# Spacing the embedding gathers of a click-rate model: extra fills, one landing at a time, and a later gate

## The chip, the cores and the metric

One core of one Trainium2 chip runs the whole program. The metric is the device time of one execution in microseconds (us), the median of several runs. PE is TensorE, DVE is VectorE, ACT is ScalarE, POOL is GpSimd, SP is the queue that issues the plain DMAs.

## The reference

For a batch of 512 the kernel looks up 26 embeddings of 64 values each, takes all pairwise products of fields, and feeds everything to a two-layer network. All is float32.

```
sparse_embed = emb_tables[field_idx[None, :], x_sparse]      # 512 x 26 x 64
z = sparse_embed.reshape(B, 26 * 64)
gram = einsum('bik,bjk->bij', sparse_embed, sparse_embed)
inner = gram[:, iu, ju]                                      # 325 pairs
dnn_in = concatenate([x_dense, z, inner], axis=-1)           # 13 + 1664 + 325 = 2002
h = relu(dnn_in @ w1 + b1)                                   # w1: 2002 x 2002
out = sigmoid(h @ w2 + b2)
```

## The kernel before, in words

**Tiles.** The batch is cut into four batch tiles (bt 0 to 3) of 128 rows. The 26 fields lie in seven field groups: six of four fields (0 to 5) and one, called LAST (6), of two. `w1` is cut into 16 row tiles (13 for the embeddings, 3 for the pair products and the dense part) and two column halves, 32 pieces that are loaded twice: once for bt 0 and 1 (phase A) and once for bt 2 and 3 (phases B1 and B2, one column half each). A "product" is one piece times one batch tile: every factor is split into a high and a low part, so a product is six matmuls of about 500 columns each, two chunks by three.

**Gathers.** An "arrival" is one (bt, group) pair: 28 of them, in the order of `ARRIVALS`. Arrivals 0 to 13 are bt 0 and 1, arrivals 14 and 15 are group LAST of bt 2 and 3, and 16 to 27 are groups 0 to 5 of bt 2 and 3 in turn. POOL issues each as indirect DMAs of 128 rows of 64 values (L819): two for group LAST, four for any other group, 104 in all. Numbered from 0, gathers 48 to 51 are arrival 13, 52 to 55 are arrivals 14 and 15, 56 to 59 are arrival 16, and 60 to 63 arrival 17. They land in a ring of five buffers `E`. From gather 4 on, POOL writes a small fill (`pace`, 64 values per partition, L827) behind each gather and waits for it before the next. POOL also waits, ahead of arrival k, until arrival k-5 was turned, and ahead of arrival 16 (`PAUSE`) until four gram rounds are done (`RESUME`), that is, all pair products of bt 0 and 1.

**What becomes of an arrival.** DVE transposes it ("turn", L942), ACT makes the high part (`x_hi`, L869), DVE the low part (`x_lo`, L955), and PE's products of that (bt, group) wait for it. ACT and DVE also copy it into `ET`, from which PE makes the gram rounds (L1035, 64 small matmuls each). Four rounds serve bt 0 and 1 (two each), four more serve bt 2 and 3 together. ACT and DVE copy a round's results into `G` (L887, L973), SP stores and reads them back into `x_in`, and the products of the three inner tiles follow. Rounds 5 to 7 write the same PSUM banks as the round ahead, so each waits for that round's copies. The end of the kernel is the drain of the last cells and a sigmoid.

**The order.** ACT, DVE, PE and SP each follow a list that `make_orders()` writes out when the program is built. It steps through all work with built-in costs and arrival times: the function `gather()` inside it says when each gather is issued (1.50 us apart) and lands. PE takes the earliest ready step among the next `AHEAD = 6` steps of `make_todo()`, so while a product's arrival is not there, later products can be put ahead of it; it never looks past a gram round that is in `HELD` (those that go on a round already begun):

```
for s in left[:AHEAD]:
    near += [s] if s[0] != "gram" or all(x[0] != "gram" for x in near) else []
    if s[0] == "gram" and s[1] in HELD:
        break
```

In the second half `make_todo()` lists the B1 products of one group (bt 2, then bt 3) and then the B2 products of a group two places earlier, and at the end, behind the B1 products of group 5, B2 products with the four gram rounds among them: two products of group 3 for bt 2, round 4, two for bt 3, round 5, and so on. Weight pieces come in a fixed order of rank through rings of five raw and seven split buffers.

Of the kernel before, what the change touches and what calls it, by code (L numbers as in the profile page):

```python
# [8 lines left out]
F32 = mybir.dt.float32  # L9
# [4 lines left out]
P = 128  # L14
# [46 lines left out]
ER = 5  # L61
PACE = 64
# [7 lines left out]
PATIENCE = 0.5  # L70
ET_REST = 0.13
LOOK = 0.5
PAUSE, RESUME = 16, 4
SOON = 4
GROUPS = P // 4
PER_BANK = 8
ROUNDS = GROUPS // PER_BANK

# [102 lines left out]
def gate_of(m):  # L181

    return SOON + 1 + 2 * (m - BEHIND)

# [29 lines left out]
def make_orders():  # L214
# [32 lines left out]
    pool_at, queue_at = 3.6, 0.0  # L247
# [5 lines left out]
    e_landed, g_issued = [], []  # L253
# [11 lines left out]
    def gather():  # L265

        nonlocal pool_at
        while len(e_landed) < len(ARRIVALS):
            k = len(e_landed)
            if k >= ER:  # L270
                if ("turn", k - ER) not in done:
                    return
                pool_at = max(pool_at, done["turn", k - ER] + HOP)
            if k == PAUSE:
                if ("gram", RESUME - 1) not in done:
                    return
                pool_at = max(pool_at, done["gram", RESUME - 1] + HOP)
            for _ in range(GROUP_GATHERS[ARRIVALS[k][1]]):
                pool_at += 1.25 if k < 2 else 1.50
                g_issued.append(pool_at)  # L280
            e_landed.append(pool_at + (1.3 if k < 2 else 1.9))

    def all_done(things):

        if any(x not in done for x in things):
            return None
        return max([done[x] for x in things], default=0.0)
# [18 lines left out]
    def update():  # L306

        nonlocal next_hi
        gather()
        while len(w_landed) < len(pieces):  # L310
            m = len(w_landed)
# [180 lines left out]
    while left or ready["act"] or ready["dve"]:  # L492
        engine = min(clock, key=lambda e: clock[e])
        others = min(clock[e] for e in clock if e != engine)
        if engine == "pe":
# [11 lines left out]
            _, at, best = min(soon)  # L507
# [19 lines left out]
        if near:  # L527
            at = min(ready[engine][op] for op in near)
# [8 lines left out]


ORDERS, USED, _ = make_orders()
ACT_OPS, DVE_OPS, PE_OPS, SP_OPS = [ORDERS[e] for e in ("act", "dve", "pe", "sp")]  # L540
RANK = {n: m for m, n in enumerate(USED)}
# [66 lines left out]
def build(nc, dense_t, idx, base, emb, w1, w2, b2, out, gram_dram):  # L608
    with ExitStack() as ctx:
        def sb(name, shape, dt):  # L610
            return ctx.enter_context(nc.sbuf_tensor(name, shape, dt))

        def sem(name):
            return ctx.enter_context(nc.semaphore(name))
# [4 lines left out]
        row_idx = sb("row_idx", [P, N_GATHERS], U32)  # L619
        ones = sb("ones", [P, P], F32)  # L620
        pace = sb("pace", [P, PACE], F32)
        warm = sb("warm", [P, 1], F32)
        E = sb("E", [P, ER, 4, K], F32)
        T = sb("T", [P, 2, WIDE, 2, P], F32)
        T6 = sb("T6", [P, 2, 2, 2, Q], F32)
        X24 = sb("X24", [P, 2, P], F32)
        ET = sb("ET", [P, GROUPS // 2, 4, Q, 2], F32)
        G = sb("G", [P, FIELDS, P], F32)
# [22 lines left out]
        dense_landed = sem("dense_landed")  # L651
        ones_ready = sem("ones_ready")
        paced = sem("paced")
        table_ready = sem("table_ready")
        et_pad_ready = sem("et_pad_ready")
        ones_row_ready = sem("ones_row_ready")
        e_landed = [sem(f"e_landed{n}") for n in range(ER)]
# [59 lines left out]
        def et_copy(bt, part, i, h, half):  # L717
# [6 lines left out]
            else:  # L724
                to = ET[64 * half + Q * h:64 * half + Q * h + Q, GROUPS // 4 * r:GROUPS // 4 * (r + 1)]
                s = slice(Q // 2 * half, Q // 2 * (half + 1))
# [10 lines left out]
        def gram_operand(bt, group):  # L737

            if bt in SPLIT:
                half, n = divmod(group, GROUPS // 2)  # L740
                return ET[64 * half:64 * half + 64, GROUPS // 4 * bt + n // 2, :, :, n % 2]
            return ET[64 * (bt % 2):64 * (bt % 2) + 64, group // 2, :, :, group % 2]
# [17 lines left out]
        def _(sp):  # L760
            sp.dma_start(x_idx[:, 0:SOON], idx[:, 0:SOON]).then_inc(first_idx_landed, 16)
            sp.dma_start(x_idx[:, SOON:N_GATHERS], idx[:, SOON:N_GATHERS]).then_inc(idx_landed, 16)
            for op in SP_OPS:
                if op[0] == "load":
# [4 lines left out]
                    elif BEHIND <= m < GATED:  # L769
                        sp.wait_ge(paced, gate_of(m) - SOON + 1)  # L770
                    if m >= RAW:
# [35 lines left out]
        @block.gpsimd  # L807
        def _(pool):
            nc.gpsimd.memset(ones[:], 1.0).then_inc(ones_ready, 1)
            nc.gpsimd.memset(ET[:, :, :, FIELDS:Q, :], 0.0).then_inc(et_pad_ready, 1)  # L810
            pool.wait_ge(idx_ready, 1)
            at = 0
            for k, (bt, g) in enumerate(ARRIVALS):
                if k >= ER:
                    pool.wait_ge(turned, k - ER + 1)  # L815
                if k == PAUSE:
                    pool.wait_ge(gram_done, RESUME)
                for j in range(GROUP_GATHERS[g]):
                    nc.gpsimd.indirect_dma_start(  # L819
                        out=E[:, k % ER, j, :], out_offset=None, in_=emb_rows,  # L820
                        in_offset=bass.IndirectOffsetOnAxis(ap=row_idx[:, at:at + 1], axis=0))\
                      .then_inc(e_landed[k % ER], 16)
                    at += 1
                    if at == SOON:
                        pool.wait_ge(idx_ready, 2)
                    if at > SOON:
                        nc.gpsimd.memset(pace[:], 0.0).then_inc(paced, 1)  # L827
                        pool.wait_ge(paced, at - SOON)

        @block.scalar  # L830
        def _(act):
# [306 lines left out]
```

## Time and profile before

| | |
|---|---|
| median of 3 runs | 217.09 us (214.1 to 218.66) |
| the profiled execution, its own time | 216.38 us |
| its span in the trace | 214.2 us |
| granted clock of TensorE | 0.997 |
| PE, DVE, ACT, POOL busy, share of the span | 94%, 69%, 61%, 60% |
| DMA moved | 39.00 MB, mean 182 GB/s |

The span runs from the first to the last instruction of the profiled execution; its own time is 2.2 us more than its span. The runs differ among themselves by some 2%. Busy shares are means over stages with different limits: at which moment PE waits, and for what, says more.

### The profile page before, as it was taken

What the parts mean: (1) busy time and instruction counts of PE and PEld (TensorE: products, weight loads), DVE (VectorE), ACT (ScalarE), POOL (GpSimd) and SP (SyncE); (2) the same over time, 40 slices, a digit from 0 to 9 for tenths busy, and PEclk for the clock granted to TensorE, in tenths of its full rate; (3) what the DMA queues carried; (4) which work ended last, traced back from release to release, by engine and by line L of the source; (5) the groups of instructions that cost most, each with busy time, mean ns of one, the idle gap of its engine ahead of it and who ended that gap; (6) DMA issues with size and microseconds to landing.
All of it is one profiled execution on the core that took longest, in us unless ns stands there. A gap on an engine that the chain in (4) does not pass through costs nothing.

```text
span 214.2 us, 3900 instructions
## 1 busy us (share of the span) xinstructions
PE 200.4 (94%) x1340; PEld 161.1 (75%) x1340; DVE 147.0 (69%) x345; ACT 129.6 (61%) x258; POOL 127.8 (60%) x210
## 2 busy tenths in 40 slices
PE   8879998997898999999999899898989999999994
PEld 8746886886686888777887688686868888787882
DVE  3569709586836858869379886885597868673473
ACT  2657515496928949977348635995696848442201
POOL 5788887887787788018878878888887300000000
PEclk9999999999999999999999999999999999999998
DMA  5676999976484822335987575687886655023100
GB/s 163 201 206 205 340 347 285 328 238 220 125 296 118 250 92 40 105 67 149 302 267 218 170 224 161 202 293 239 275 259 188 202 177 166 35 34 63 32 0 0
DMA packets 15388, 39.00 MB, mean 182 GB/s; under 512 B 3881, under 2 KB 5281, under 8 KB 15369
## 3 DMA queue, kind: packets, MB, share of 16 engines
q1 hardware_dynamic: 11688, 35.27, 51.4%
q0 software_dynamic: 3328, 3.41, 7.4%
q8 instruction: 10, 0.16, 0.3%
q10 hardware_dynamic: 353, 0.08, 0.2%
q14 instruction: 9, 0.07, 0.2%
HBM read 37.71 MB, written 0.69 MB: 179 GB/s over the span
## 4 chain that ended last, share of the span: by engine, by line
PE 41%; POOL 38%; issue 9%; DMA 5%; DVE 4%; ACT 2%; POOLq 0%; DVEq 0%; ACTq 0%
PE slot L1062 36%; POOL E L819 33%; POOL pace L827 5%; DMA E<-emb,row_idx 4%; PE slot L1035 4%; DVE G L973 1%; ACT w_hi L843 1%; DMA x_idx<-idx 1%; DVE x_lo L955 1%; DVE slot L999 1%; ACT x_hi L869 0%; DVE T L942 0%; DVE ET L960 0%; ACT result L898 0%; POOLq L815 0%
## 5 line engine op out<-in xcount | busy, mean ns | idle before, releaser
L819 POOL DMA_INDIRECT E<-emb,row_idx x104 | 110.0, 1057 | 39.7 <-POOL pace L827 26.5
L1062 PE MATMUL slot<-w_hi,x_hi 128*128 128x500 f32 (+6 forms) x256 | 102.3, 400 | 9.2 <-DVE x_lo L955 7.7
L1062 PE MATMUL slot<-w_lo,x_hi 128*128 128x500 f32 (+6 forms) x256 | 99.8, 390 | 0.0
L1062 PE MATMUL slot<-w_hi,x_lo 128*128 128x500 f32 (+6 forms) x256 | 99.6, 389 | 0.0
L925 DVE TENSOR_TENSOR w_lo<-w_raw,w_hi 128x500 fp32r<-128x500 f32 (+6 forms) x128 | 80.0, 670 | 16.1 <-ACT w_hi L843 15.7
L843 ACT CAST w_hi<-w_raw 128x1000 fp32r<-128x1000 f32 (+6 forms) x64 | 65.2, 1029 | 26.8 <-PE slot L1062 15.1
L1062 PEld LDWEIGHTS slot<-w_hi,x_hi 128*128 128x128 f32 (+3 forms) x256 | 48.2, 188 | 24.1 <-DVE x_lo L955 12.2
L1062 PEld LDWEIGHTS slot<-w_hi,x_lo 128*128 128x128 f32 (+3 forms) x256 | 48.3, 189 | 9.9
L1062 PEld LDWEIGHTS slot<-w_lo,x_hi 128*128 128x128 f32 (+3 forms) x256 | 48.4, 189 | 9.2 <-issue 0.2
L874 ACT COPY ET<-T 32x128 f32<-32x128 f32 (+4 forms) x90 | 32.5, 362 | 2.1
L942 DVE STREAM_TRANSPOSE T<-E 128x256 f32<-128x256 f32 x24 | 10.6, 443 | 19.6 <-DMA E<-emb,row_idx 19.5
L869 ACT CAST x_hi<-T 128x256 fp32r<-128x256 f32 x24 | 9.7, 405 | 20.3 <-DVE T L942 20.1
L827 POOL MEMSET pace<- 128x64 f32 x100 | 16.7, 167 | 0.1
L973 DVE COPY G<-slot 26x208 f32<-26x208 f32 x31 | 11.5, 370 | 5.4 <-PE slot L1035 4.4
L960 DVE COPY ET<-T 32x128 f32<-32x128 f32 (+3 forms) x54 | 13.6, 251 | 1.6
L887 ACT COPY G<-slot 26x208 f32<-26x208 f32 x33 | 10.7, 324 | 5.7 <-PE slot L1035 4.8
L955 DVE TENSOR_TENSOR x_lo<-T,x_hi 128x256 fp32r<-128x256 f32 x24 | 10.2, 424 | 3.4 <-ACT x_hi L869 3.3
L999 DVE SCALAR_TENSOR_TENSOR slot<-slot,w_all 128x500 f32<-128x500 f32 (+1 forms) x16 | 10.7, 692 | 2.2 <-PE slot L1062 2.1
L1035 PEld LDWEIGHTS slot<-ET 64*64 64x64 f32 x512 | 8.5, 135 | 3.4 <-issue 2.1
L1035 PE MATMUL slot<-ET 64*64 64x52 f32 x512 | 9.4, 221 | 0.5 <-DVE G L973 0.5
L955 DVE TENSOR_TENSOR x_lo<-x_in,x_hi 117x128 fp32r<-117x128 f32 (+2 forms) x12 | 3.4, 287 | 8.4 <-ACT x_hi L861 8.4
L861 ACT CAST x_hi<-x_in 117x128 fp32r<-117x128 f32 (+2 forms) x12 | 3.4, 297 | 9.3 <-DMA x_in<-gram_dram 4.7
(33 smaller groups left out, 48.4 us busy)
## 6 DMA issues: line engine op xcount, KB each, us to landing
w_raw<-w SPq DMA_DIRECT2D x32, 501.0 KB, 4.7
w_raw<-w SPq DMA_DIRECT2D x32, 500.0 KB, 4.4
E<-emb,row_idx POOLq DMA_INDIRECT x104, 3.9
w_all<-w SPq DMA_DIRECT2D x1, 1001.0 KB
gram_dram<-G SPq DMA_DIRECT2D x8, 84.5 KB
x_in<-gram_dram SPq DMA_DIRECT2D x8, 42.0 KB
x_in<-G SPq DMA_DIRECT2D x4, 58.5 KB
x_in<-G SPq DMA_DIRECT2D x4, 19.5 KB
```

Of the source, the lines that this page charges most:

```text
L819: nc.gpsimd.indirect_dma_start(out=E[:, k % ER, j, :], out_offset=None, in_=emb_rows, in_offset=bass.IndirectOffsetOnAxis(ap=row_idx[:, at ...
L827: nc.gpsimd.memset(pace[:], 0.0).then_inc(paced, 1)
L843: nc.scalar.copy(w_parts(m)[0], w_source(m)).then_inc(w_hi_ready, 1)
L874: nc.scalar.copy(*et_copy(bt, part, i, h, half)).then_inc(et_by_act, 1)
L887: nc.scalar.copy(gram_place(bt % 2, s, rnd), gram_view(bt, s, b)).then_inc(g_copied_act, 1)
L925: nc.vector.tensor_tensor(lo[:, cols], w_source(m)[:, cols], hi[:, cols].bitcast(F32), ALU.subtract)\
L955: nc.vector.tensor_tensor(lo, src, hi.bitcast(F32), ALU.subtract).then_inc(x_split, 1)
L960: nc.vector.tensor_copy(*et_copy(bt, part, i, h, half)).then_inc(et_by_dve, 1)
L973: nc.vector.tensor_copy(gram_place(bt % 2, s, rnd), gram_view(bt, s, b)).then_inc(g_copied_dve, 1)
L999: nc.vector.scalar_tensor_tensor(out=acc, in0=acc, scalar=0.0, in1=w2_all[:, at:at + width], op0=ALU.max, op1=ALU.mult, accum_out=parts[:, ...
L1035: last = nc.tensor.matmul(slot[AUX[bt]][64 * c:64 * c + 64, at:at + 2 * FIELDS], e.rearrange("k s f -> k (s f)"), e[:, :, 0:FIELDS], start ...
L1062: last = nc.tensor.matmul(slot[s][:, q * BANK:q * BANK + CHUNKS[h][q][1]], x, w[:, cols], start=(first and m == 0), stop=(end and m == 2))
```

## The change

Behind each of the arrivals 8 to 13 POOL writes three more fills, into a tile `eased` of its own, and waits for them. The gathers of arrivals 14, 15 and 16 lose their `pace` fills; ahead of each one POOL waits until the gather before has landed. The wait for the fourth gram round moves from arrival 16 to arrival 17. `gather()` of the planner is told the same: 2.60 us for each gather of arrivals 14 to 16, and 0.5 us more behind arrivals 8 to 13; so the written-out lists of ACT, DVE, PE and SP may come out in another order.

```diff
-PAUSE, RESUME = 16, 4
+SLOW = (14, 17)
+PAUSE, RESUME = 17, 4
 SOON = 4
+EASED, EASE = (8, 14), 3
...
             for _ in range(GROUP_GATHERS[ARRIVALS[k][1]]):
-                pool_at += 1.25 if k < 2 else 1.50
+                pool_at += 1.25 if k < 2 else 2.60 if k in range(*SLOW) else 1.50
                 g_issued.append(pool_at)
             e_landed.append(pool_at + (1.3 if k < 2 else 1.9))
+            pool_at += 0.5 if k in range(*EASED) else 0.0
...
+        eased = sb("eased", [P, EASE, PACE], F32)
...
-            at = 0
+            at, fills = 0, 0
+            landed = [0] * ER
             for k, (bt, g) in enumerate(ARRIVALS):
                 if k >= ER:
                     pool.wait_ge(turned, k - ER + 1)
                 if k == PAUSE:
                     pool.wait_ge(gram_done, RESUME)
                 for j in range(GROUP_GATHERS[g]):
+                    if k in range(*SLOW):
+                        before = k if j else k - 1
+                        pool.wait_ge(e_landed[before % ER], landed[before % ER])
+                    landed[k % ER] += 16
                     nc.gpsimd.indirect_dma_start(
                         out=E[:, k % ER, j, :], out_offset=None, in_=emb_rows,
...
-                    if at > SOON:
+                    if at > SOON and k not in range(*SLOW):
+                        fills += 1
                         nc.gpsimd.memset(pace[:], 0.0).then_inc(paced, 1)
-                        pool.wait_ge(paced, at - SOON)
+                        pool.wait_ge(paced, fills)
+                if k in range(*EASED):
+                    for n in range(EASE):
+                        nc.gpsimd.memset(eased[:, n], 0.0).then_inc(eased_by, 1)
+                    pool.wait_ge(eased_by, EASE * (k - EASED[0] + 1))
```

## Rows read from the trace of the kernel before

**Rows 1.** Who waited for whom, PE only: us in total, times, longest.

```profile
PE slot L1062 <- DVE x_lo L955: 7.7, 10, 1.4
```

**Rows 2.** Timeline of PE: its four waits after 100 us (start, us, what, idle before).

```profile
118.84 0.50 PE L1062 MATMUL slot<-w_hi,x_hi 128*128 128x500 f32 x1 [1.38 <-DVE x_lo L955]
...
134.78 0.49 PE L1062 MATMUL slot<-w_hi,x_hi 128*128 128x500 f32 x1 [0.62 <-DVE x_lo L955]
148.19 0.49 PE L1062 MATMUL slot<-w_hi,x_hi 128*128 128x500 f32 x1 [0.86 <-DVE x_lo L955]
...
160.03 0.50 PE L1062 MATMUL slot<-w_hi,x_hi 128*128 128x500 f32 x1 [0.65 <-DVE x_lo L955]
```

**Rows 3.** The chain that ended last, 95 to 176 us (start, us, what).

```profile
95.75 0.95 POOL E L819
...
154.73 3.88 DMA E<-emb,row_idx
...
160.03 15.31 PE slot L1062 x66
```

**Rows 4.** Timeline of POOL: two early fills; gathers 51, 52, 56, 60 and 103.

```profile
0.31 0.10 POOL L1131 MEMSET const-bfloat16-1.0<- 128x1 bf16 x1
0.34 0.10 POOL L1131 MEMSET const-uint8-127<- 128x1 uint8 x1
...
78.98 0.95 POOL L819 DMA_INDIRECT E<-emb,row_idx  x1 [0.27 <-POOL pace L827]
79.93 0.17 POOL L827 MEMSET pace<- 128x64 f32 x1
80.36 0.95 POOL L819 DMA_INDIRECT E<-emb,row_idx  x1 [0.27 <-POOL pace L827]
...
95.75 0.95 POOL L819 DMA_INDIRECT E<-emb,row_idx  x1 [10.11 <-PE slot L1035]
...
101.88 0.95 POOL L819 DMA_INDIRECT E<-emb,row_idx  x1 [0.27 <-POOL pace L827]
...
166.97 0.95 POOL L819 DMA_INDIRECT E<-emb,row_idx  x1 [0.27 <-POOL pace L827]
```

**Rows 5.** Tile E, issue to landing, in windows around 79, 80.4 and 107 us.

```profile
DMA to landing us min/median/max: 2.8/2.8/2.8
...
DMA to landing us min/median/max: 2.6/2.7/2.7
...
DMA to landing us min/median/max: 3.1/4.1/4.1
```

**Rows 6.** Timeline of DVE: turns of arrivals 12, 13, 16; last low part.

```profile
78.06 0.45 DVE L942 STREAM_TRANSPOSE T<-E 128x256 f32<-128x256 f32 x1
...
84.17 0.45 DVE L942 STREAM_TRANSPOSE T<-E 128x256 f32<-128x256 f32 x1
...
104.71 0.45 DVE L942 STREAM_TRANSPOSE T<-E 128x256 f32<-128x256 f32 x1 [1.53 <-DMA E<-emb,row_idx]
...
170.52 0.41 DVE L955 TENSOR_TENSOR x_lo<-T,x_hi 128x256 fp32r<-128x256 f32 x1
```

**Rows 7.** Timeline of PE: gram rounds 2, 3, 4 and 5.

```profile
90.76 1.18 PE L1035 MATMUL slot<-ET 64*64 64x52 f32 x64
...
93.75 1.18 PE L1035 MATMUL slot<-ET 64*64 64x52 f32 x64 [0.26 <-DVE G L973]
...
175.27 1.18 PE L1035 MATMUL slot<-ET 64*64 64x52 f32 x64
...
179.31 1.18 PE L1035 MATMUL slot<-ET 64*64 64x52 f32 x64
```

**Rows 8.** Busy time by stretch: from:to, length, engines, PEclk, DMA share, GB/s.

```profile
78.00:95.00 17.00, 16.74 (x308) 13.41 (x308) 12.65 (x40) 13.58 (x37) 6.28 (x12) 1.00 0.28 63
95.00:102.00 7.00, 6.77 (x29) 5.25 (x30) 6.88 (x16) 5.26 (x12) 5.16 (x9) 1.00 0.60 139
102.00:115.00 13.00, 13.00 (x59) 10.80 (x58) 8.11 (x20) 6.63 (x13) 10.68 (x18) 1.00 0.80 267
```

More of the change, by code:

```diff
@@ L653, in build @@
         paced = sem("paced")
+        eased_by = sem("eased_by")
         table_ready = sem("table_ready")
```

## The prediction

> **What bounds the kernel now.** I read four views in this order. First who waited for whom: PE is the engine whose idle time counts, and nearly all of it is spent waiting for a low part of the embeddings, 7.7 us in ten waits [rows 1]. Then the timeline of PE, for where these waits lie: ahead of 100 us PE starves little; behind 100 us it stops four times, for 1.38, 0.62, 0.86 and 0.65 us, 3.51 us in all [rows 2]. Then the chain of waits, for what ends last in that stretch: from 95.75 us on it runs along POOL's gathers, not along PE, until the last stop at 160.03 us, from where PE needs no arrival that is late [rows 3]. Last POOL's own timeline: gathers 0 to 55 run without a break until the pause, POOL then sits idle for 10.11 us until the fourth gram round is done, and from gather 60 at 101.88 us to gather 103 at 166.97 us it needs 65.09 us for 43 steps, 1.51 us each [rows 4]. A pair of arrivals is eight gathers, 12.1 us. PE's work for a pair is eight products. The last stretch of the chain on PE is 66 matmuls in 15.31 us [rows 3], eleven products of 1.39 us, so eight are 11.1 us. PE is thus faster than the gathers in the second half, and the time at which gather 60 is issued sets when the last arrival is there. This is the quantity to follow.
>
> **The change part by part.**
>
> Fills behind arrivals 8 to 13. A fill of this size is busy 0.17 us [rows 4]. Three in a row are 0.51 us if they go one by one; the early constant fills follow each other at 0.03 us [rows 4], which would make three 0.17 + 0.06 = 0.23 us, and a hop of the semaphore on each would make 0.6 us. I take 0.5 us, since these fills write 64 values as the row of 0.17 us does, and the constant fills one. Five such groups lie ahead of the last gather of arrival 13, which moves from 78.98 to 81.5 us (80.2 to 82.0). The sixth runs while POOL waits for that gather's landing, and costs nothing. What hides the five: the turns of arrivals 12 and 13 begin at 78.06 and 84.17 us without waiting for a DMA [rows 6]; gather 51 lands 2.8 us behind its issue [rows 5], at 81.8 us, so arrival 13 has 2.4 us in hand against a slip of 2.5. Arrivals 8 to 12 slip less. I cost this at nothing for PE in the first half, and at up to 0.5 us if DVE's place in line is reached sooner; since the second half waits for POOL anyway, such a slip of PE would be swallowed there.
>
> Gathers 52 to 59 one landing at a time. Now the step is a landing instead of 1.4 us. In the quiet stretch up to 95 us (DMA share 0.28, 63 GB/s [rows 8]) a gather lands 2.7 us behind its issue [rows 5]; behind 102 us (share 0.80, 267 GB/s [rows 8]) the same takes 4.1 us [rows 5], and gather 59, issued 1.97 us ahead of gather 60, let the turn of arrival 16 wait until 104.71 us [rows 4, 6], some 4.8 us. So: gather 52 at 81.5 + 2.7 = 84.2 us; four steps at 2.7 take it to gather 56 at 95.0 us. Steps 56 to 58 lie in the stretch where the weight loads come back (share 0.60 [rows 8]); I take the mean of 2.7 and 4.1, 3.4 us, three times: gather 59 at 105.2 us. It is followed by gather 60 without a fill, 0.95 + 0.27 us later [rows 4]: 106.4 us.
>
> Behind POOL's waits nothing else is queued but its own later gathers and fills; the queue of SP is not passed, because the loads that wait for `paced` belong to the first gathers, whose fills stay. DVE stands in its list at the turn of arrival 16 until gather 59 has landed, now near 109 us in place of 104.7, and split weights are queued behind that turn. That costs only PE time that the later arrivals would cost anyway.
>
> The gate. The fourth gram round ends near 95 us; POOL reaches arrival 17 only at 106.4 us. The wait is passed at once. So what the change takes out, 10.11 us of pause [rows 4], it puts back as eight landings, and more: gather 60 slips from 101.88 to 106.4 us, by 4.6 us.
>
> The Trainium skill weighs here too (DMA: Bandwidth & Descriptors, the section on the anatomy of one DMA on the SWDGE path): some 2.0 us fixed plus the bytes over 436 GB/s. For 32 KB that is an estimate of 2.1 us, below the 2.7 us of the quiet row and far below 4.1. With 2.1 a step gather 60 would come near 99.5 us and the sum would be a gain. The trace does not agree: the rows decide for 2.7 and more.
>
> What PE makes of a slip of 4.6 us. With the order of before, PE would end 4.6 us less what is in hand later. But the planner is told the slip (2.60 us a gather, and the eased arrivals), and its window of six steps lets B2 products go ahead of a B1 product whose arrival is not there. I follow it to the last arrival. Its low part ended at 170.93 us [rows 6] and now does at 175.5. The two products that need it take 2.8 us, with 0.1 us for a restart: round 4 begins at 178.4 us, where it began at 175.27 [rows 7]. The two B2 products that stood between rounds 4 and 5 have by then been done while PE waited. Round 5 must wait for the copies of round 4, and PE may look past no such round. Rounds 2 and 3 show the copies' price with one product between: 93.75 - 90.76 = 2.99 us from start to start, with PE idle at the end [rows 7]. So round 5 begins at 181.35 us, against 179.31: 2.0 us later. From round 5 to the end the work is the same. In general the time moves by the slip of gather 60 less 2.6 us.
>
> **The sum.** Fills +2.5, waits for landing in place of the pause +2.1, work done ahead -2.6: **+2.0 us**. The profiled execution took 216.38 us (its span 214.2 and 2.2 around it): 218.4. The median of the runs shown is 0.7 us above it, so I give 219.1 us on its scale, +0.9%. With all landings at 2.6 us and the cheapest fills (gather 51 at 80.2, gather 60 near 102.2), the slip is 0.4 us and the time moves by -2.2: 214.9. With the dearest fills, 3.0 us quiet steps (2.7 and the 0.27 us that an issue needs) and 4.8 us loaded ones, gather 60 is at 112.5 us: +8, 225.
>
> **The rivals.**
>
> Slower, by loaded landings. The three steps of arrival 16 run into the weight loads. If each takes 4.8 us as gather 59 did, gather 60 is at 81.5 + 2.7 + 10.8 + 14.4 + 1.2 = 110.6 us, the slip 8.7 us and the time +6.1: 223.2. For it speaks the last landing of arrival 16 [rows 6]; against it that four gathers were in flight there, and now one. It decides over 2% (4.3 us, a slip of 6.9) when the three steps together exceed 12.5 us, 4.2 us each.
>
> Faster, by short landings. If a landing step is under 2.4 us, also beside the loads, gather 60 (81.5 + 8 steps + 1.2) comes ahead of 101.88 us, and the earlier it comes the more of PE's four stops goes. All four are 3.51 us, with 0.1 for each restart -3.9 us, 213.2; that takes steps of 2.0 us (eight of them 0.4 us shorter put gather 60 3.2 us earlier). The Trainium skill's fit, above, would put the step in between. Against it speaks that not one landing of the quiet stretch is under 2.6 us [rows 5]. It can hardly pass 2%, since PE has no more than these stops to give back in the second half.
>
> No effect. The planner's new order hides the whole slip: more products than two are taken ahead, or the gram rounds come to lie otherwise and cost no wait for copies (1.8 us less). Then 217 us. The limit of six steps and the ring of seven split buffers speak against more.
>
> **Chances.** Forecast, +0 to +4.3: 0.5. Loaded landings: 0.28. Short landings: 0.12. Planner hides it: 0.1. A measurement of this kernel tells about 2% from no change, as its runs lie 2% apart. Faster by over 2%: 0.05, from the upper end of the short landings and a fall of PE's waits ahead of 100 us that I don't see. Slower by over 2%: 0.28. Within: 0.67. The range, 215.0 to 223.5, reaches from the cheapest fills and landings to just over the loaded ones.
>
> **What would show it.** Gather 52 near 84 us, gather 56 near 95, gather 60 near 106 and no wait for a gram round ahead of it: if gather 60 comes before 102 us, the step on landings is wrong. PE's stops between 120 and 175 us should be shorter than the slip, with B2 products ahead of B1 ones, rounds 4 and 5 next to each other with a wait for copies of nearly 2 us. If PE stops for `w_lo` there, the rings are the bound and I am too low. If the stops behind 100 us are gone, the short landings hold. Wrong altogether would be a difference that arises ahead of gather 52.

## The result, and the profile after

The change made the kernel slower: 228.11 us median of 10 runs against 217.68 us of 10, 10.4 us more; the ratio is 1.0529 with a 95% interval of 1.0451 to 1.0607, some 11.5 us. All ratios here use only the runs within 1.5% of their kernel's fastest, which leaves two runs each of e2, e8 and e10 below and leaves out the profiled executions of e2, e6, e8, e9 and e10. Forecast was 219.1 us, range 215.0 to 223.5. The profiled execution took 229.51 us, with a span of 227.6 us against 214.2 and a mean granted clock of 0.97 against 0.997.

The timeline of POOL shows the cause first. These rows are gathers 51, 52, 58, 59, 60 and 103; they answer to [rows 4].

```profile
81.42 0.95 POOL L830 DMA_INDIRECT E<-emb,row_idx  x1 [0.27 <-POOL pace L839]
82.66 0.34 POOL L843 MEMSET eased<- 128x64 f32 x3
84.71 1.27 POOL L830 DMA_INDIRECT E<-emb,row_idx  x1 [1.71 <-DMA E<-emb,row_idx]
...
108.24 0.94 POOL L830 DMA_INDIRECT E<-emb,row_idx  x1 [4.12 <-DMA E<-emb,row_idx]
112.87 0.94 POOL L830 DMA_INDIRECT E<-emb,row_idx  x1 [3.69 <-DMA E<-emb,row_idx]
114.12 0.94 POOL L830 DMA_INDIRECT E<-emb,row_idx  x1 [0.30 <-issue]
...
178.45 1.08 POOL L830 DMA_INDIRECT E<-emb,row_idx  x1 [0.27 <-POOL pace L839]
```

The chain that ended last follows the same gathers (start, us, what: a DMA row is a gather from its issue to its landing, here gathers 52 to 57, and an issue row what passes until the next one starts).

```profile
84.71 4.04 DMA E<-emb,row_idx
...
89.01 2.66 DMA E<-emb,row_idx
...
91.72 0.72 issue
92.44 2.64 DMA E<-emb,row_idx
...
95.34 2.71 DMA E<-emb,row_idx
...
98.81 4.05 DMA E<-emb,row_idx
...
103.12 4.86 DMA E<-emb,row_idx
```

Seven steps of one landing each, from gather 52 at 84.71 to gather 59 at 112.87 us, are 4.30, 3.43, 2.90, 3.47, 4.31, 5.12 and 4.63 us: 28.16 us in all. Of these 25.4 us are landings, with 4.4 us for gather 58, and 2.8 us the issues: 0.2 to 0.3 us, but 0.7 to 0.8 us ahead of gathers 54 and 56, the first of their arrivals. Gather 60 is issued at 114.12 us in place of 101.88, a slip of 12.2 us; the last gather at 178.45 in place of 166.97, 11.5 us later. The gate does nothing: what ends POOL's wait ahead of gather 60 is not a gram round.

What lies beside the long steps is seen on SP's own timeline of the same stretch (plain DMAs as they are issued).

```profile
85.18 0.33 SPq L779 DMA_DIRECT2D w_raw<-w  x1
89.74 1.00 SPq L793 DMA_DIRECT2D x_in<-G  x1
90.79 1.11 SPq L798 DMA_DIRECT2D gram_dram<-G  x2
91.94 1.68 SPq L793 DMA_DIRECT2D x_in<-G  x2
...
96.60 0.52 SPq L779 DMA_DIRECT2D w_raw<-w  x1
...
102.45 0.98 SPq L779 DMA_DIRECT2D w_raw<-w  x2
...
105.14 30.16 SPq L779 DMA_DIRECT2D w_raw<-w  x9
```

A half-megabyte weight load goes out 0.5 us behind gather 52, which takes 4.04 us to land. The loads of the second half begin at 96.60 us, and gathers 56 to 58 take 4.05, 4.86 and 4.4 us. Gathers 53 to 55 between them land in 2.64 to 2.71 us, the price of the quiet rows of before, though the stores of the pair products go out beside gather 53. That the plain DMAs lengthen a landing is argued from this nearness in time; no run moved them by themselves. The timeline of e4 (below) fits it in part: there that load goes out 1.8 us behind gather 52, which takes 2.65 us, and the next two take 3.37 and 3.90 us, the second with stores beside it and no weight load.

PE's stops (timeline, those above 1.7 us) answer to [rows 2, 7].

```profile
33.12 0.49 PE L1078 MATMUL slot<-w_hi,x_hi 128*128 128x500 f32 x1 [1.82 <-DVE x_lo L971]
...
119.41 0.54 PE L1078 MATMUL slot<-w_hi,x_hi 128*128 128x500 f32 x1 [4.36 <-DVE x_lo L971]
...
127.08 0.50 PE L1078 MATMUL slot<-w_hi,x_hi 128*128 128x500 f32 x1 [1.76 <-DVE x_lo L971]
...
149.53 0.49 PE L1078 MATMUL slot<-w_hi,x_hi 128*128 128x500 f32 x1 [2.11 <-DVE x_lo L971]
...
191.12 1.79 PE L1051 MATMUL slot<-ET 64*64 64x52 f32 x64 [1.79 <-DVE G L989]
```

The longest, 4.36 us, is for a product of arrival 14, whose last gather had landed when gather 54 was issued, at 92.44 us. DVE's timeline tells why; it answers to [rows 6].

```profile
115.34 0.45 DVE L958 STREAM_TRANSPOSE T<-E 128x256 f32<-128x256 f32 x1 [6.45 <-DMA E<-emb,row_idx]
115.82 0.69 DVE L1015 SCALAR_TENSOR_TENSOR slot<-slot,w_all 128x502 f32<-128x502 f32 x1
...
117.23 0.62 DVE L965 COPY X<-T 64x64 f32<-64x64 f32 x2
117.88 1.27 DVE L941 TENSOR_TENSOR w_lo<-w_raw,w_hi 128x500 fp32r<-128x500 f32 x2
119.07 0.28 DVE L971 TENSOR_TENSOR x_lo<-X,x_hi 128x128 fp32r<-128x128 f32 x1
```

DVE stands 6.45 us at the turn of arrival 16, and the drains, the copies of arrival 14 and its low part are queued behind.

Busy time by stretch (columns as in [rows 8]) shows something that before had not: lower granted clock.

```profile
120.00:126.00 6.00, 5.32 (x17) 3.95 (x16) 4.85 (x12) 3.69 (x7) 4.91 (x9) 0.74 0.86 278
126.00:132.00 6.00, 4.92 (x22) 4.10 (x23) 5.06 (x12) 3.74 (x10) 4.91 (x9) 1.00 0.46 121
150.00:156.00 6.00, 6.00 (x22) 4.83 (x21) 4.49 (x10) 4.45 (x7) 5.04 (x8) 0.72 0.74 227
...
192.00:198.00 6.00, 6.00 (x112) 4.92 (x106) 3.73 (x9) 2.43 (x6) 0.00 (x0) 0.77 0.59 169
```

Behind the stops of 4.36, 2.11 and 1.79 us the granted clock is 0.74, 0.72 and 0.77 of full speed over six us. PE's busy time rose from the page's 200.4 to 208.2 us for the same 1340 matmuls, so of the 13.4 us between the two spans 7.8 are longer matmuls and 5.6 are more idle time. Of the 7.8 us, 1.0 lies in the fifty matmuls on `ones` that run ahead of the first product (8.73 us against 7.69).

One more row of the chain says where PE takes over; it answers to [rows 3].

```profile
149.53 38.70 PE slot L1078 x162
```

From 149.53 us to gram round 4 the chain runs on PE, without a wait for an arrival. In the kernel before it got there at 160.03 us. By this chain the late gathers hold PE up until 149.53 us, and from there PE's own work sets the end.

### The profile page after: what moved, and what is told of

The parts are those of the page before. It is cut to its first block, busy times and chain, and to the rows that moved or that the text cites. A ratio compares the mean times of both kernels' runs of the same rounds, so it can differ in the third digit from the quotient of the medians.

```text
span 227.6 us, 3910 instructions
## 1 busy us (share of the span) xinstructions
PE 208.2 (91%) x1340; PEld 167.2 (73%) x1340; DVE 147.1 (65%) x344; ACT 129.6 (57%) x259; POOL 127.6 (56%) x220
## 4 chain that ended last, share of the span: by engine, by line
POOL 39%; PE 31%; DMA 14%; issue 12%; DVE 2%; POOLq 0%; ACT 0%; DVEq 0%
POOL E L830 33%; PE slot L1078 29%; DMA E<-emb,row_idx 13%; POOL pace L839 5%; PE slot L1051 2%; DVE G L989 1%; DMA x_idx<-idx 1%; POOL eased L843 1%; DVE slot L1015 1%; DVE w_lo L941 0%; DVE T L958 0%; DVE x_lo L971 0%; ACT result L914 0%; POOLq L821 0%; DVE wrap L921 0%
## 5 line engine op out<-in xcount | busy, mean ns | idle before, releaser
L1078 PE MATMUL slot<-w_hi,x_hi 128*128 128x500 f32 (+6 forms) x256 | 104.8, 409 | 13.2 <-DVE x_lo L971 12.6
L1078 PE MATMUL slot<-w_lo,x_hi 128*128 128x500 f32 (+6 forms) x256 | 102.0, 398 | 0.0
L1078 PE MATMUL slot<-w_hi,x_lo 128*128 128x500 f32 (+6 forms) x256 | 101.7, 397 | 0.0
L941 DVE TENSOR_TENSOR w_lo<-w_raw,w_hi 128x500 fp32r<-128x500 f32 (+6 forms) x128 | 80.4, 670 | 20.9 <-ACT w_hi L859 20.5
L859 ACT CAST w_hi<-w_raw 128x1000 fp32r<-128x1000 f32 (+6 forms) x64 | 65.4, 1029 | 36.5 <-PE slot L1078 19.0
L1078 PEld LDWEIGHTS slot<-w_hi,x_hi 128*128 128x128 f32 (+3 forms) x256 | 49.6, 194 | 29.0 <-DVE x_lo L971 17.3
L1078 PEld LDWEIGHTS slot<-w_hi,x_lo 128*128 128x128 f32 (+3 forms) x256 | 49.7, 194 | 10.4
L1078 PEld LDWEIGHTS slot<-w_lo,x_hi 128*128 128x128 f32 (+3 forms) x256 | 49.7, 194 | 9.6 <-issue 0.2
L989 DVE COPY G<-slot 26x208 f32<-26x208 f32 x31 | 11.5, 371 | 8.0 <-PE slot L1051 7.2
L839 POOL MEMSET pace<- 128x64 f32 x92 | 15.4, 167 | 0.1
L976 DVE COPY ET<-T 32x128 f32<-32x128 f32 (+4 forms) x54 | 13.5, 251 | 1.7
L1051 PE MATMUL slot<-ET 64*64 64x52 f32 x512 | 10.7, 230 | 2.1 <-DVE G L989 2.0
L1015 DVE SCALAR_TENSOR_TENSOR slot<-slot,w_all 128x500 f32<-128x500 f32 (+1 forms) x16 | 10.8, 691 | 2.3 <-PE slot L1078 2.1
L1023 PE MATMUL slot<-ones 128*128 128x128 f32 x50 | 8.7, 359 | 1.0 <-POOL ones L814 1.0
```

The lines of the kernel that those rows point to most:

```text
L859: nc.scalar.copy(w_parts(m)[0], w_source(m)).then_inc(w_hi_ready, 1)
L941: nc.vector.tensor_tensor(lo[:, cols], w_source(m)[:, cols], hi[:, cols].bitcast(F32), ALU.subtract)\
L976: nc.vector.tensor_copy(*et_copy(bt, part, i, h, half)).then_inc(et_by_dve, 1)
L989: nc.vector.tensor_copy(gram_place(bt % 2, s, rnd), gram_view(bt, s, b)).then_inc(g_copied_dve, 1)
L1015: nc.vector.scalar_tensor_tensor(out=acc, in0=acc, scalar=0.0, in1=w2_all[:, at:at + width], op0=ALU.max, op1=ALU.mult, accum_out=parts[:, ...
L1051: last = nc.tensor.matmul(slot[AUX[bt]][64 * c:64 * c + 64, at:at + 2 * FIELDS], e.rearrange("k s f -> k (s f)"), e[:, :, 0:FIELDS], start ...
```

## The experiments

The theory after the result: the time follows the issue of gather 60, and the landings that POOL waits for price it. Rivals: the fills, the place of the turn of arrival 16 in DVE's list, the new order of PE, the place of the gathers among loads and stores. All ratios are to the kernel before on the same chip.

**e1, fills alone.**

```diff
-SLOW = (14, 17)
-PAUSE, RESUME = 17, 4
+SLOW = (0, 0)
+PAUSE, RESUME = 16, 4
```

> Only the three fills behind arrivals 8 to 13, with the planner told of them; arrivals 14 to 16 and the gate as before. If the landings set the time: gather 60 still hangs on the fourth gram round, so it is issued within 1 us of 101.9 and the time is that of the kernel before, ratio 0.995 to 1.01. If the fills are the cause (a later first half or another order): at least 2 us of the 11, ratio 1.01 to 1.05.

Measured: 217.99 us, ratio 1.0032 (0.9982 to 1.0081). The fills are not the cause. The profile of e1 is not quite that of before: PE stopped 1.52 and 0.81 us at 76.08 and 82.33 us, the fourth round and with it gather 60 came 2.3 us later than before, at 104.15 us, more than I had expected. The fills themselves need not be the reason, for the lists are new too: e6 below writes no such fills and PE stops 0.94 us at 81.09 us, and e5, with the fills and the lists of before, has no stop between 70 and 100 us.

**e2, no fills.**

```diff
-EASED, EASE = (8, 14), 3
+EASED, EASE = (0, 0), 3
```

> The changed kernel without the fills. If the landings set the time: gather 52 near 82.8 in place of 84.7 us, gather 60 near 112, so about 2 us less than the changed kernel, ratio to before 1.04 to 1.05. If the fills are the cause: ratio 1.00 to 1.02.

Measured: 228.09 us, ratio 1.0406 (1.0270 to 1.0541). Gather 52 was at 82.08, gather 60 at 111.23 us. As expected of the landings; the wide interval doesn't say what the fills add.

**e3, the gate alone.**

```diff
-PAUSE, RESUME = 16, 4
+PAUSE, RESUME = 17, 4
```

> The kernel before with the gate moved from arrival 16 to arrival 17 and nothing else. If the issue of gather 60 sets the time: it comes at 95.8 in place of 101.9 us, PE's stops behind 115 us shrink, ratio 0.98 to 0.99. If the gathers of arrival 16 must not lie among the stores and fetches of the pair products: those come later, PE stops between 95 and 115 us, ratio 1.00 to 1.02.

Measured: 213.68 us, ratio 0.9855 (0.9768 to 0.9941): faster than both kernels. The timelines of POOL (gathers 59 and 60) and of PE (all stops behind 100 us but one of 0.23 us ahead of a gram round):

```profile
89.62 0.95 POOL L819 DMA_INDIRECT E<-emb,row_idx  x1 [0.27 <-POOL pace L827]
95.29 0.95 POOL L819 DMA_INDIRECT E<-emb,row_idx  x1 [4.55 <-PE slot L1035]
```

```profile
118.63 0.49 PE L1062 MATMUL slot<-w_hi,x_hi 128*128 128x500 f32 x1 [1.62 <-DVE x_lo L955]
...
166.99 0.50 PE L1062 MATMUL slot<-w_hi,x_hi 128*128 128x500 f32 x1 [0.31 <-DVE x_lo L955]
```

Arrival 16 goes out at the old pace ahead of the gate, gather 60 comes 6.6 us earlier, and three of PE's four stops of before, 2.13 us in all, shrink to one of 0.31 us. The first stop, 1.38 us in [rows 2], stays, at 1.62 us: there the low part of arrival 15 waits for ACT, which stands behind a weight load, and no gather is waited for. `PAUSE` is read by the planner too, so the lists of ACT, DVE and PE are new (on PE's, four products lie elsewhere). What part of the gain is theirs was not run apart.

**e4, the turn of arrival 16 later on DVE.**

```diff
+put_behind(DVE_OPS, ("turn", 16), ("x_lo", 2, LAST))
+put_behind(ACT_OPS, ("x_hi", 2, 0), ("x_hi", 2, LAST))
```

`put_behind` takes a step out of a list and puts it back behind another; the rest is the changed kernel.

> The changed kernel with the turn of arrival 16 moved on DVE's list from ahead of the drains and of arrival 14's copies to behind arrival 14's low part (and ACT's high part of arrival 16 likewise). PE's stop of 4.4 us near 119 us should fall to 1 or 2 us in any case. If the late arrivals set the time: the stops behind it grow by nearly as much, ratio to before 1.045 to 1.053. If the place in DVE's list is a cost of its own: 4 to 6 us less than the changed kernel, ratio 1.025 to 1.035.

Measured: 230.97 us, ratio 1.0616 (1.0511 to 1.0722). PE's timeline:

```profile
118.85 0.49 PE L1087 MATMUL slot<-w_hi,x_hi 128*128 128x500 f32 x1 [1.61 <-DVE x_lo L980]
124.67 0.78 PE L1087 MATMUL slot<-w_hi,x_hi 128*128 128x500 f32 x1 [2.83 <-DVE x_lo L980]
...
162.13 0.78 PE L1087 MATMUL slot<-w_hi,x_hi 128*128 128x500 f32 x1 [2.70 <-DVE x_lo L980]
```

The stop of 4.36 us fell to 1.61 us, the next ones grew, and nothing was won. The place in DVE's list moves PE's waiting, and does not end it. The ratio came out above the expected band; gather 60 was at 114.85 us and the clock 0.954.

**e5, the order of before.** POOL as in the changed kernel; `gather()` of the planner keeps the times of before, so all lists are those of before.

```diff
+TOLD_PAUSE = 16
...
-            if k == PAUSE:
+            if k == TOLD_PAUSE:
...
-                pool_at += 1.25 if k < 2 else 2.60 if k in range(*SLOW) else 1.50
+                pool_at += 1.25 if k < 2 else 1.50
...
-            pool_at += 0.5 if k in range(*EASED) else 0.0
```

> POOL as in the changed kernel, the written-out lists of ACT, DVE, PE and SP as in the kernel before. If the late gathers set the time: the slip of gather 60 stays near 12 us, and PE has only the 1.5 us in hand that the order of before left: ratio to before 1.05 to 1.06, no better than the changed kernel. If the new order is a cost of its own (gram rounds 4 and 5 next to each other): that stop of 1.8 us goes and the ratio falls to 1.03 to 1.04.

Measured: 226.76 us, ratio 1.0532 (1.0438 to 1.0627), gather 60 at 112.16 us. Giving the new order back wins nothing. But the two orders lose in different places (timelines of DVE and of PE):

```profile
98.19 0.31 DVE L954 STREAM_TRANSPOSE T<-E 128x128 f32<-128x128 f32 x1 [6.18 <-DMA E<-emb,row_idx]
```

```profile
100.83 1.96 PE L1051 MATMUL slot<-ET 64*64 64x52 f32 x64 [6.50 <-DVE G L989]
```

In the lists of before the turns of arrivals 14 and 15 stand on DVE ahead of copies into `G` that a gram round needs. With one landing at a time DVE waits 6.18 us for arrival 15, and PE 6.50 us for the copies. The new order has these turns behind the copies and no such stop, but the stops of 4.36, 2.11 and 1.79 us.

**e6, the order of after.** The reverse: POOL as before, the planner told as in the changed kernel.

```diff
+TOLD_PAUSE, TOLD_SLOW, TOLD_EASED = 17, (14, 17), (8, 14)
...
-                pool_at += 1.25 if k < 2 else 1.50
+                pool_at += 1.25 if k < 2 else 2.60 if k in range(*TOLD_SLOW) else 1.50
...
+            pool_at += 0.5 if k in range(*TOLD_EASED) else 0.0
```

> POOL as in the kernel before, the lists as in the changed kernel. If the late gathers set the time: ratio 0.995 to 1.01. If the new order is a cost of its own: the stop of 1.8 us between gram rounds 4 and 5 and what it does to the clock, ratio 1.01 to 1.02.

Measured: 217.32 us, ratio 1.0004 (0.9955 to 1.0053). The stop of 1.79 us between rounds 4 and 5 was there; the time doesn't show it.

**e7, arrivals 14 and 15 alone.**

```diff
-SLOW = (14, 17)
-PAUSE, RESUME = 17, 4
+SLOW = (14, 16)
+PAUSE, RESUME = 16, 4
...
-EASED, EASE = (8, 14), 3
+EASED, EASE = (0, 0), 3
```

> One landing at a time for arrivals 14 and 15 alone, gate ahead of arrival 16, no added fills. If the issue of gather 60 sets the time: the four landings fit into the pause (gather 55 near 93 us, gate near 95), gather 60 stays within 1 us of 101.9, ratio 0.995 to 1.01. If single landings cost something besides (arrival 14 and 15 late for PE, DVE stuck at their turns): ratio 1.015 or more.

Measured: 215.68 us, ratio 0.9993 (0.9946 to 1.0041). Gather 55 went out at 94.54, gather 56 at 96.58, gather 60 at 102.34 us: four landings fit into the pause, with 0.84 us of it left, and cost nothing that the ratio shows.

**e8, arrival 16 alone.**

```diff
-SLOW = (14, 17)
+SLOW = (16, 17)
...
-EASED, EASE = (8, 14), 3
+EASED, EASE = (0, 0), 3
```

> One landing at a time for arrival 16 alone, gate ahead of arrival 17, no added fills. If the issue of gather 60 sets the time: four landings of 3 to 3.7 us from 87.5 us on put it at 98 to 101 us, 1 to 4 us earlier than before, ratio 0.985 to 0.998. If waiting for landings is a cost wherever it lies: ratio over 1.01.

Measured: 219.09 us, ratio 1.0029 (0.9953 to 1.0106). Gather 60 was at 102.55 us, not at 98 to 101: again the landings were dearer than I took them. The ratio says as before, but two of ten runs make it, and the medians are 219.09 against 216.53 us, 1.2% apart; a loss of 1% is not ruled out. That the changed kernel costs so much more than e7 and e8 together fits the pause of 10.11 us: it has room for four landings, not for eight.

**e9, the gate at arrival 18.**

```diff
-PAUSE, RESUME = 16, 4
+PAUSE, RESUME = 18, 4
```

> The kernel before with the gate ahead of arrival 18. If PE's stops for late arrivals were what the earlier gate move gave back: nearly nothing is left behind 125 us, so the ratio is that of the gate at 17, 0.98 to 0.99. If gathers that run on beside the stores and fetches of the pair products cost something: over 0.99.

Measured: 213.88 us, ratio 0.9873 (0.9804 to 0.9942). Gather 60 at 92.60 us buys no more than at 95.29: behind 105 us PE has only the stop for arrival 15, 1.55 us, and one of 0.23 us ahead of a gram round, so an earlier gather has nothing to give.

**e10, a wait ahead of every second gather.**

```diff
-                    if k in range(*SLOW):
+                    if k in range(*SLOW) and j % 2 == 0:
```

> The changed kernel with a wait for landings only ahead of every second gather of arrivals 14 to 16: four waits in place of eight, the same gathers in the same stretch. If the landings that POOL waits for are the price: four steps of 1.25 and 3 to 4.5 us, gather 60 at 101 to 106 us, ratio to before 1.00 to 1.02. If it is the place of the gathers among loads and stores: as the changed kernel, 1.04 to 1.055.

Measured: 220.64 us, ratio 1.013 (1.0036 to 1.0225). The same gathers in the same stretch, half the waits (timeline of POOL, gathers 52, 53, 54, 56, 58 and 60):

```profile
84.51 1.27 POOL L830 DMA_INDIRECT E<-emb,row_idx  x1 [1.71 <-DMA E<-emb,row_idx]
86.08 0.94 POOL L830 DMA_INDIRECT E<-emb,row_idx  x1 [0.30 <-issue]
89.89 0.94 POOL L830 DMA_INDIRECT E<-emb,row_idx  x1 [2.87 <-DMA E<-emb,row_idx]
...
95.77 0.94 POOL L830 DMA_INDIRECT E<-emb,row_idx  x1 [3.69 <-DVE T L954]
...
101.57 1.08 POOL L830 DMA_INDIRECT E<-emb,row_idx  x1 [3.60 <-DMA E<-emb,row_idx]
...
104.43 1.47 POOL L830 DMA_INDIRECT E<-emb,row_idx  x1 [0.30 <-issue]
```

A pair takes 5.4 to 5.9 us, where one gather took 2.9 to 5.1; gather 60 comes 9.7 us earlier than in the changed kernel and the ratio loses 4 of its 5.3 percent. The lists are those of the changed kernel, so the price is the wait for each landing, and not the place of the gathers.

**e11, a product between rounds 4 and 5.**

```diff
+step = product("B2", 8, 0, 2)
+PE_OPS.remove(step)
+PE_OPS.insert(PE_OPS.index(("gram", 5)), step)
```

> The changed kernel with one B2 product (row tile 8, batch tile 2) moved on PE's list from behind gram round 5 to between rounds 4 and 5, where PE stops for 1.8 us. The stop falls to some 0.4 us. If a stop costs its own length: 1.4 us less than the changed kernel. If the lower granted clock behind it is a cost of the stop: no fall of the clock there, and 2.5 to 3 us less, ratio to before 1.035 to 1.045.

Measured: 226.66 us, ratio 1.0471 (1.0413 to 1.0530). The stop fell to 0.23 us, and the granted clock stayed up where the changed kernel had 0.77:

```profile
192.00:198.00 6.00, 5.02 (x139) 3.90 (x139) 5.59 (x12) 4.13 (x9) 0.00 (x0) 1.00 0.52 164
```

That the shorter stop kept it up is not shown, for e10 has the stop of 1.79 us ahead of round 5, at 183.79 us, and no fall behind it either:

```profile
183.00:189.00 6.00, 5.21 (x141) 4.41 (x141) 5.22 (x11) 3.75 (x8) 0.00 (x0) 1.00 0.54 145
```

What the stop is worth stays open: the ratio is 0.006 lower, some 1.3 us, but gather 60 came 1.3 us earlier too, and the intervals overlap.

All runs by the issue of gather 60 (from one profile each) and the ratio; the planner's lists differ too, except that e5 has those of before, and e6 and e10 those of the changed kernel:

| kernel | gather 60, us | slip, us | ratio |
|---|---|---|---|
| e9, gate at 18 | 92.60 | -9.3 | 0.9873 |
| e3, gate at 17 | 95.29 | -6.6 | 0.9855 |
| before | 101.88 | 0 | 1 |
| e7 | 102.34 | +0.5 | 0.9993 |
| e8 | 102.55 | +0.7 | 1.0029 |
| e6 | 102.91 | +1.0 | 1.0004 |
| e1 | 104.15 | +2.3 | 1.0032 |
| e10, pairs | 104.43 | +2.6 | 1.013 |
| e2 | 111.23 | +9.4 | 1.0406 |
| e5 | 112.16 | +10.3 | 1.0532 |
| e11 | 112.83 | +11.0 | 1.0471 |
| after | 114.12 | +12.2 | 1.0529 |
| e4 | 114.85 | +13.0 | 1.0616 |

## Why the prediction was wrong

**The quantity was right, the way from it to the end only in part.** I had chosen the issue of gather 60 as what to follow; over thirteen kernels the ratio rises with it, within the intervals, whatever the order or the fills. But I followed it to the last arrival, and in the changed kernel the last arrival is not waited for: the chain is on PE from 149.53 us on.

**The step that failed is the price of the landings**, "four steps at 2.7" and "3.4 us, three times". I put seven steps at 21.0 us; they took 28.16. Two errors add up. What POOL needs to issue behind a wait was left out of each step: 2.8 us. The landings themselves were 4.4 us longer than I took them. Of the first four, three kept the 2.7 us, and the one with the weight load of 85.18 us beside it took 4.04. The stretch's mean share of 0.28 [rows 8] made it look quiet as a whole, and [rows 5] show only its cheap landings: one gather of before, issued at 77.59 us, took 3.5. For the last three I took a mean of the quiet and the loaded row, where the loaded rows alone (4.1 and 4.8 us) were the nearest; they took 4.05, 4.86 and 4.4. So the slip was 12.2 us, not 4.6. The loaded-landings rival had the right mechanism: its 14.4 us for the last three steps stand against 14.06. At 223.2 us it was still too cheap, since it left the first four steps at 2.7, 10.8 us against 14.10. My dearest case, gather 60 at 112.5 us and 225 us, was nearer still, and the range stopped short of it.

The Trainium skill's fit (DMA: Bandwidth & Descriptors, anatomy of one DMA on the SWDGE path) gives an estimate of 2.1 us for such a DMA, and the trace doesn't agree: the least of these seven landings is 2.6 us and the most 4.9. The Trainium skill's section on latency and other measured facts, on the same page, gives HBM's access latency as 0.2 us on average and 2 us at high load, and a spread of 2.2 us between these two landings is of that size; no run here shows that it is HBM and not the queues.

**The fills** were priced rightly on POOL: behind one group of them a gather starts at 51.55 us, 1.90 us behind the one before, 0.51 us more than a plain step of 1.39, and gather 52 came at 84.71 where I had 84.2. "Nothing for PE in the first half" stands as far as the ratio of e1 goes, which bounds fills and lists together at 0.8%; its two stops are those of a new list as much as of the fills.

**The dead gate and what hides behind POOL** were right: no gram round is waited for in the changed kernel. That the gate alone, with the lists that go with it, was a gain of 1.5% I didn't see, since I priced the three parts only together. My floor of 3.5 us for PE's stops had it in it, but counted the 1.38 us of arrival 15 in, which no earlier gather gave back. That "ahead of 100 us PE starves little" was misread besides: 4.2 of the 7.7 us in [rows 1] lie ahead of 100 us.

**Work done ahead, -2.6 us, is the second step that failed.** The order came out as I had followed it: B2 products ahead of B1 ones, round 5 next to round 4, with a stop of 1.79 us where I had 1.8. PE's stops from 115 to 175 us are 8.5 us, less than the slip, as I had said. But round 5 begins 11.8 us later than before, at 191.12 us, on a slip of 12.2: 0.4 us won, not 2.6. I had PE end its other work ahead of the last arrival, with two products left behind it. In the trace PE has not stopped since 149.53 us when the last low part is ready:

```profile
184.32 0.42 DVE L971 TENSOR_TENSOR x_lo<-T,x_hi 128x256 fp32r<-128x256 f32 x1
```

The fall of the clock behind the stop at 149.53 us lies on that stretch of PE: 6 us at 0.72 of full speed are, as an estimate, 1.7 us of work lost. What part of the missing 2.2 us it makes is not settled. And "from round 5 to the end the work is the same" left out that it can take longer: 36.5 us against 34.9, with the granted clock at 0.77 in its first part. So 12.2 less 0.4 plus 1.6 make the 13.4 us between the two spans, where I had 4.6 less 2.6.

**DVE's list.** I wrote that the wait at the turn of arrival 16 "costs only PE time that the later arrivals would cost anyway". e4 agrees: with that stop cut by 2.75 us the time did not fall.

## What to carry to other kernels

A wait for a transfer makes its whole latency the step, and the latency to use is that of the moment and place where the wait will stand, with the issue behind it, not that of the quietest row; bound it by the loaded rows when plain DMAs lie in the same stretch. Count such waits against the pause that they replace: four fitted, eight did not. When several edits come in one change, price each alone against the chain as well: here the gate was a gain of 1.5%, and the landings together with it a loss of 4 to 5%. Where one issue time sets the end, follow it through every variant, expect no gain beyond the stops that it causes, and look where the chain leaves it.

## What the hardware showed that was not expected

TensorE's granted clock fell behind stops. In the changed kernel it fell behind those of 1.82, 4.36, 2.11 and 1.79 us, and the kernel before has no stop over 1.45 us between its products and no fall until they end. Four rows of PE's timeline, two ahead of and two in the fall behind 33.12 us:

```profile
33.91 0.38 PE L1078 MATMUL slot<-w_hi,x_hi 128*128 128x500 f32 x1
34.13 0.39 PE L1078 MATMUL slot<-w_lo,x_hi 128*128 128x500 f32 x1
...
35.16 0.62 PE L1078 MATMUL slot<-w_lo,x_hi 128*128 128x500 f32 x1
35.58 0.62 PE L1078 MATMUL slot<-w_hi,x_lo 128*128 128x500 f32 x1
```

From start to start such matmuls are 0.22 to 0.23 us apart at 2.4 GHz, as from 33.91 to 34.13, and 0.42 us, from 35.16 to 35.58, at 1.2 GHz; the fall lasted some 3.3 us, from 34.36 to 37.66 us. Not each long stop was followed by one: behind that of 1.76 us at 127.08 us the clock stayed at 1.00, and so it did in e10 behind 1.94 us at 33.31 us and 1.79 us at 183.79 us. A stop can then have two prices, its length and slower work behind it; what the second one adds to the end was not measured by itself.

A single gather of 32 KB, alone in its queue, took 2.6 to 4.9 us to land within one stretch of 30 us, while in e10 two in flight took 5.4 to 5.9 us a pair, issue and landing together.
